# An attention and expert layer on one core: a gate of 17 steps, expert tiles weighed partly on GpSimd, tasks and loads in a new order

## What was changed

The gate picks its two experts from the shifted logits instead of from the probabilities, in 17 steps instead of 22, and needs the exponentials only at step 12. ScalarE no longer weighs expert tiles: it copies them raw from ring A, and GpSimd weighs them in SBUF at the start of mix; VectorE still weighs those of ring D. One more tile (e2b) moves to ring A, several tasks move by some slots. split0 stands ahead of mix2 and mix3. In the last bodies the expert tiles are regrouped, the output of the last batch is stored in one piece, and GpSimd waits for the second normalised tile before mix2. The loads of the first k are shared between two queues.

```diff
-WARM_FIRST, WARM_LAST = 40, 14
-GATE_STEPS = 22
+WARM_FIRST, WARM_LAST = 40, 10
+GATE_STEPS = 17
+MIX_STEPS = 5
...
-    (26, "xn2_t", -1, "A"), (27, "k", 2, "A"), (30, "logits", -1, "D"), (33, "e2a", -2, "D"), (36, "e2b", -2, "D"),
-    (38, "ctx0", 0, "D"), (41, "rows3", 0, "A"), (44, "e3a", -2, "D"), (47, "e3b", -2, "A"), (53, "rows0", 1, "A"),
-    (57, "e0a", -1, "D"), (60, "e0b", -1, "A"),
+    (26, "xn2_t", -1, "A"), (27, "k", 2, "A"), (30, "logits", -1, "D"), (33, "e2a", -2, "D"), (36, "e2b", -2, "A"),
+    (38, "ctx0", 0, "D"), (41, "rows3", 0, "A"), (47, "e3a", -2, "D"), (51, "e3b", -2, "A"), (55, "rows0", 1, "A"),
+    (59, "e0a", -1, "D"), (63, "e0b", -1, "A"),
...
-LAST_BODY = {"e1a": 1, "e1b": 1, "e2a": 2, "e2b": 2, "e3a": 7, "e3b": 7}
-
-LAST_BATCH = {"e1b": "e2a", "e2a": "e1b"}
+LAST_BODY = {"e1a": 1, "e1b": 1, "e2a": 2, "e2b": 2, "e3a": 17, "e3b": 17}
+
+LAST_BATCH = {"e1b": "e2a", "e2a": "e3a", "e2b": "e1b", "e3a": "e2b"}
...
-GATE_AT, GATE_EXP_AT, GATE_ON_AT = 31, 33, 35
-POOL_ORDER = ("split1", "biases", "x_bias", "mix1", "norm", "split2", "norm2", "qsplit", "ksplit", "split3", "mix2",
-              "mix3", "split0", "mix0")
+GATE_AT, GATE_EXP_AT = 31, 34
+POOL_ORDER = ("split1", "biases", "x_bias", "mix1", "norm", "split2", "norm2", "qsplit", "ksplit", "split3", "split0",
+              "mix2", "mix3", "mix0")
...
+            if b == B - 2 and name == "e3a":
+                return "A"
...
-        def weigh_operands(eng, b, name):
+        def prod_of(eng, b, name):
 
             t, half = e_of(name)
-            if t >= 2:
-                eng.wait_ge(mixed, 16 * b + 4 * (t - 1))
-            elif b > 0:
-                wait(eng, mixed, 16 * (b - 1) + 4 * (t + 3))
-            four = slice(NE // 2 * half, NE // 2 * (half + 1))
-            return e_tile(name, b)[:, :], combine_w[:, b % 2, t, four], prod[:, t % 2, four, :]
+            wait(eng, mixed, MIX_STEPS * (QT * b + t - 1))
+            return prod[:, t % 2, 4 * half:4 * half + 4, :]
...
-            load_rows(sync, 0, 0, 0)
+            load_rows(sync, 0, 0, 0, (0, 1))
+            sync.wait_ge(k_cleared[0], 2)
+            load_rows(sync, 0, 1, 0, (1,))
+            load_rows(sync, 0, 0, 0, (2,))
             load_rows(sync, 0, 0, 1)
...
                 e_taken(pool, f"e{t}a", b)
                 e_taken(pool, f"e{t}b", b)
+                pool.wait_ge(gate, GATE_STEPS * (b + 1))
+                raw = slice(4 if (f"e{t}a", b) in d_at else 0, NE)
+                pool.tensor_tensor(prod[:, t % 2, raw, :], prod[:, t % 2, raw, :],
+                                   combine_w[:, b % 2, t, raw].unsqueeze(2).to_broadcast([P, raw.stop - raw.start, P]),
+                                   ALU.mult).then_inc(mixed, 1)
+                pool.wait_ge(mixed, n + 1)
                 pool.tensor_tensor(sum4[:, :, :], prod[:, t % 2, 0:4, :], prod[:, t % 2, 4:8, :], ALU.add)\
                     .then_inc(mixed, 1)
...
                             pool.tensor_tensor(rstd2[:, :], var_eps2[:, :], neg_half[:, :], ALU.pow)\
                                 .then_inc(ln2_centred, 2)
+                            pool.wait_ge(xn2_ready, B)
...
-                    act.wait_ge(gate, GATE_STEPS * (b + 1))
-                    a_made(act, name, b)
-                    bank, w, result = weigh_operands(act, b, name)
-                    for e in range(NE // 2):
-                        last = act.activation(result[:, e, :], bank[:, P * e:P * e + P], ACT.Copy, scale=w[:, e:e + 1])
-                    last.then_inc(a_done, 1)
+                    take(b, name, prod_of(act, b, name).rearrange("p e d -> p (e d)"), bank[:, :])
...
-                        if name == "proj" and b == B - 1:
+                        if name == "e3b" and b == B - 2:
                             keep_warm(k_rows[1][:, 0, :], WARM_LAST)
```

More of the change, by code:

```diff
@@ L33 @@
 V_PITCH = 32 + HD + 1
+FAR_BELOW = -1e38
 BF16_ONES = float(np.array([0x3F803F80], np.uint32).view(np.float32)[0])
@@ L188, in build @@
         logits = sb("logits", [P, QT, TOPW])
-        g4 = sb("g4", [P, 10, QT])
-        g10 = sb("g10", [P, 10, QT, TOPW])
+        g4 = sb("g4", [P, 7, QT])
+        g10 = sb("g10", [P, 8, QT, TOPW])
         true_w = sb("true_w", [P, QT, NE])
@@ L307, in split_qk, with load_row, load_rows @@
                               ALU.subtract).then_inc(qk_split[n], 1)
[L309 to L316, removed]
+        def load_row(eng, b, n, t, high):
+            rows, part = ((q_rows[b % 2], Q_TERMS[t]), (k_rows[b % 2], K_TERMS[t]))[n]
+            eng.wait_ge(qk_split[n], 4 * b + (1, 2, 4)[part])
+            eng.dma_start(rows[t::HD, 4 * high:4 * high + 4, :], qk_parts[64 * high:64 * high + 64, n, part, :])\
+                .then_inc(rows_high if high else rows_low, 16)
+        def load_rows(eng, b, n, high, parts=(0, 1, 2)):
+            for part in parts:
+                for t in range(6):
+                    if (Q_TERMS, K_TERMS)[n][t] == part:
+                        load_row(eng, b, n, t, high)
         @block.sync
@@ L363, in _ @@
                 if 0 <= b < B:
-                    sync.wait_ge(mixed, 16 * b + (4 if b == B - 1 else 16))
+                    sync.wait_ge(mixed, MIX_STEPS * (QT * b + (1 if b == B - 1 else QT)))
                     if b == B - 1:
-                        d_taken(sync, "e2b", b)
-                        sync.dma_start(out_v[:, b, 0:3 * P], y[:, 0:3, :].rearrange("p t d -> p (t d)"))\
-                            .then_inc(y_free, 16)
                         d_taken(sync, "e3b", b)
-                        sync.dma_start(out_v[:, b, 3 * P:], y[:, 3, :]).then_inc(y_free, 16)
-                    else:
-                        sync.dma_start(out_v[:, b, :], y[:, :, :].rearrange("p t d -> p (t d)")).then_inc(y_free, 16)
+                    sync.dma_start(out_v[:, b, :], y[:, :, :].rearrange("p t d -> p (t d)")).then_inc(y_free, 16)
                 if 0 <= body + 1 < B:
                     put_max_rows(body + 1, 0)
-            sync.wait_ge(y_free, 16 * (B + 1))
+            sync.wait_ge(y_free, 16 * B)
         @block.gpsimd
@@ L435, in mix @@
             def mix(b, t):
-                n = 16 * b + 4 * t
+                n = MIX_STEPS * (QT * b + t)
                 e_taken(pool, f"e{t}a", b)
                 e_taken(pool, f"e{t}b", b)
+                pool.wait_ge(gate, GATE_STEPS * (b + 1))
[4 more added lines that the diff above has]
+                pool.wait_ge(mixed, n + 1)
                 pool.tensor_tensor(sum4[:, :, :], prod[:, t % 2, 0:4, :], prod[:, t % 2, 4:8, :], ALU.add)\
                     .then_inc(mixed, 1)
-                pool.wait_ge(mixed, n + 1)
+                pool.wait_ge(mixed, n + 2)
                 pool.tensor_tensor(sum2[:, :, :], sum4[:, 0:2, :], sum4[:, 2:4, :], ALU.add).then_inc(mixed, 1)
-                pool.wait_ge(mixed, n + 2)
+                pool.wait_ge(mixed, n + 3)
                 pool.tensor_tensor(sum1[:, :], sum2[:, 0, :], sum2[:, 1, :], ALU.add).then_inc(mixed, 1)
-                pool.wait_ge(mixed, n + 3)
+                pool.wait_ge(mixed, n + 4)
                 if t == 0:
@@ L579, in _ @@
                             act.wait_ge(k_cleared[0], 2)
-                            load_rows(act, 0, 1, 0)
+                            load_rows(act, 0, 1, 0, (0, 2))
                             load_rows(act, 0, 1, 1)
@@ L656, in take_task @@
                     dve.wait_ge(xb_ready, b + 1)
-                    wait(dve, mixed, 16 * (b - 1))
+                    wait(dve, mixed, MIX_STEPS * QT * (b - 1))
                     V.scalar_tensor_tensor(
@@ L667, in take_task, with last_sums @@
                 else:
+                    t, half = e_of(name)
                     dve.wait_ge(gate, GATE_STEPS * (b + 1))
[L669 to L673, removed]
+                    V.tensor_tensor(prod_of(dve, b, name), bank[:, :].rearrange("p (e d) -> p e d", e=4),
+                                    combine_w[:, b % 2, t, 4 * half:4 * half + 4].unsqueeze(2).to_broadcast([P, 4, P]),
+                                    ALU.mult).then_inc(d_done, 1)
+            def last_sums(half):
                 b = B - 1
                 for e in range(4 * half, 4 * half + 4):
-                    for t in tokens:
+                    for t in range(1, QT):
                         at = d_at[f"e{t}{'ab'[half]}", b]
@@ L698, in gate_step @@
                     d_taken(dve, "logits", b)
-                elif k == 2:
-                    dve.wait_ge(gate_exp, b + 1)
+                    step = V.reduce_max(g4[:, 0, :], logits[:, :, :], AX_X, negate=True)
                 else:
                     dve.wait_ge(gate, n + k)
-                if k == 0:
-                    step = V.reduce_max(g4[:, 0, :], logits[:, :, :], AX_X, negate=True)
-                elif k == 1:
+                if k == 1:
                     wait(dve, gate_exp, b)
@@ L708, in gate_step @@
                 elif k == 2:
```

(56 more changed lines are left out.)

## What the kernel has to compute

```python
q, k, v = (split_heads(tlin(layernorm(x), w, s, b)) for w, s, b in ...)
attn = softmax(einsum('bhqd,bhkd->bhqk', q, k) / sqrt(8))
x = x + tlin(merge(einsum('bhqk,bhkd->bhqd', attn, v)), w_o, s_o, b_o)
t = layernorm(x).reshape(-1, 128)
probs = softmax(t @ gate_w.T + gate_b)              # 10 columns
weights, selected = top_k(probs, 2)
true_w = weights * (selected < 8)
norm_w = true_w / where(true_w.sum(-1) > 0, true_w.sum(-1), 1)
combine_w = einsum('tk,tke->te', norm_w, one_hot(selected, 10))[:, :8]
expert_out = einsum('td,edh->teh', t, expert_w) + expert_b
x = x + einsum('te,teh->th', combine_w, expert_out)
```

## Where the time went without the edit

| what | before |
|---|---|
| time, median of 3 runs | 535.21 us (533.76 to 537.75) |
| profiled execution: its own time / span | 533.79 us / 532.0 us |
| PE (TensorE) busy | 469.9 us, 88% |
| DVE (VectorE) busy | 439.5 us, 83% |
| ACT (ScalarE) busy | 348.1 us, 65% |
| POOL (GpSimd) busy | 245.0 us, 46% |
| from 121 to 457 us: PE, DVE, ACT, POOL busy of 56 us | 51 to 53, 48 to 50, 38 to 42, 19 to 28 us |
| mean granted TensorE clock, share of full speed | 0.966 |

### Its profile

The page is one execution under the profiler, slowest core; times in us unless marked ns, Lnnn a source line. Parts: engine busy times, 40 slices in busy tenths (PEclk is TensorE's granted clock), DMA queues, the critical chain, the costliest instruction groups (busy, mean ns, idle before and its releaser), DMA issues.

```text
span 532.0 us, 8536 instructions
## 1 busy us (share of the span) xinstructions
PE 469.9 (88%) x2806; PEld 149.4 (28%) x2806; DVE 439.5 (83%) x962; ACT 348.1 (65%) x704; POOL 245.0 (46%) x388
## 2 busy tenths in 40 slices
PE   6489988989999989997999979998899979998866
PEld 4122222322233213331232212332232212332342
DVE  6899799989898989899798977979789988962247
ACT  3036788787776667676777667776677668777311
POOL 7669511460457237562358226563332225222552
PEclk9577999999999999999999989999999999999978
DMA  7311001200120002100120002100120000000001
GB/s 253 109 41 57 28 2 57 73 0 4 51 77 1 2 23 86 43 0 23 46 82 2 1 22 65 64 1 1 43 83 26 2 21 1 3 4 21 0 2 38
DMA packets 19636, 19.38 MB, mean 36 GB/s; under 512 B 3845, under 2 KB 17285, under 8 KB 19593
## 3 DMA queue, kind: packets, MB, share of 16 engines
q1 hardware_dynamic: 18632, 18.06, 10.3%
q10 hardware_dynamic: 960, 0.79, 0.4%
HBM read 3.23 MB, written 2.10 MB: 10 GB/s over the span
## 4 chain that ended last, share of the span: by engine, by line
PE 58%; DVE 20%; ACT 11%; POOL 5%; issue 5%; DMA 0%; POOLq 0%; ACTq 0%; DVEq 0%
PE pv_bank L870 18%; PE a_bank L846 12%; DVE neg_max L632 11%; PE d_bank L929 6%; ACT probs L566 5%; PE d_bank L857 4%; ACT prod L554 4%; PE a_bank L929 4%; PE a_bank L896 3%; PE d_bank L916 2%; PE d_bank L925 2%; PE d_bank L900 1%; PE d_bank L931 1%; DVE prod L670 1%; POOL sum L440 1%
## 5 line engine op out<-in xcount | busy, mean ns | idle before, releaser
L632 DVE TENSOR_REDUCE neg_max<-d_bank 128x1 f32<-128x512 f32 x512 | 331.0, 682 | 46.8 <-PE d_bank L857 44.6
L566 ACT ACTIVATE probs<-a_bank 128x512 f32<-128x512 f32 x512 | 278.2, 599 | 89.3 <-PE a_bank L846 88.7
L846 PE MATMUL a_bank<-q_rows,k_rows 64*128 64x512 bf16 x512 | 169.5, 389 | 23.7 <-ACT prod L554 11.4
L857 PE MATMUL d_bank<-k_rows,q_rows 64*128 64x512 bf16 x512 | 175.3, 397 | 9.9 <-DMA k_rows<-qk_parts 8.0
L870 PE MATMUL pv_bank<-probs,v_ones 128*32 128x512 f32 x1024 | 138.2, 612 | 0.0
L440 POOL TENSOR_TENSOR sum<-prod 128x512 f32<-128x512 f32 x29 | 36.9, 1273 | 147.3 <-ACT prod L554 126.6
L846 PEld LDWEIGHTS a_bank<-q_rows,k_rows 64*128 64x128 bf16 x512 | 37.5, 93 | 201.0 <-ACT probs L566 125.6
L857 PEld LDWEIGHTS d_bank<-k_rows,q_rows 64*128 64x128 bf16 x512 | 37.7, 94 | 31.3 <-DVE neg_max L632 21.8
L929 PE MATMUL d_bank<-w_exp,xn_t 128*128 128x512 f32 x82 | 45.2, 633 | 0.0
L670 DVE TENSOR_TENSOR prod<-d_bank,combine_w 128x512 f32<-128x512 f32 x35 | 24.1, 689 | 24.2 <-PE d_bank L931 18.0
L554 ACT ACTIVATE prod<-a_bank,combine_w 128x128 f32<-128x128 f32 x92 | 26.2, 370 | 24.7 <-PE a_bank L931 7.6
(11 more groups left out here) (121 smaller groups left out, 460.0 us busy)
## 6 DMA issues: line engine op xcount, KB each, us to landing
q_rows<-qk_parts SPq DMA_DIRECT2D x96, 64.0 KB, 2.1
k_rows<-qk_parts SPq DMA_DIRECT2D x84, 64.0 KB, 2.1
x_all<-x SPq DMA_DIRECT2D x8, 256.0 KB, 6.2
layer_out<-y SPq DMA_DIRECT2D x7, 256.0 KB, 2.0
k_rows<-qk_parts ACTq DMA_DIRECT2D x12, 64.0 KB, 2.1
w_exp<-experts SPq DMA_DIRECT2D x1, 512.0 KB
q_rows<-max_rows SPq DMA_DIRECT2D x32, 16.0 KB
q_rows<-zero_rows SPq DMA_DIRECT2D x6, 64.0 KB
```

The costliest lines, as they stand in the source:

```text
L566: act.activation(probs[:, a % NPROBS, :], a_tile("st", a)[:, :], ACT.Exp).then_inc(a_done, 1)
L632: V.reduce_max(neg_max[:, n % 2, t, c:c + 1], d_tile("s", u)[:, :], AX_X, negate=True)\
L846: T_.matmul(a_tile("st", a)[:, :], k_rows[b % 2][strip, pair, keys], q_rows[b % 2][strip, pair, :], start=True, stop=True).then_inc(a_fill ...
L857: T_.matmul(d_tile("s", u)[:, :], q_rows[b % 2][strip, pair, queries], k_rows[b % 2][strip, pair, :], start=True, stop=True).then_inc(d_fi ...
```

## Timing with the edit

Run time went down by 2.8%.

The changed kernel takes 520.28 us (519.15 to 521.24, 4 runs) where the kernel before took 534.49 us on the same chip: a ratio of 0.9723, 95% interval 0.9673 to 0.9774, so 14.2 us or 2.8% less. The forecast was 521.0 us.

What follows compares the result with a forecast made beforehand. The prediction took TensorE, busy 88% of the span, as the bound and its idle time in the bodies as what can be won. Terms of 8 + 5 + 1.5, about 14.5 us off 535.2, gave 521.0 us, range 512.0 to 530.0.

Steps and rivals of the forecast that it cites:

- TensorE's idle time, not VectorE's load, is what can be won: In the eight bodies: TensorE, busiest at 88% of the span against VectorE's 83%, idles, and that idle time can be won.
- the 1.7 us a body that were forecast: VectorE in each body: one weighing and five gate steps fewer save about 1.7 us of 49.
- The order gives 8 us: GpSimd's queue in the bodies: split0 ahead of mix2 takes back 8 us of TensorE's 9.7 us wait for split maxima.
- The six recorded waits: TensorE's waits behind GpSimd's split of the maxima, 9.7 us in all, of which 8 us were counted as gain.
- Copies instead of weighings give 5 us: Ring A in the bodies: ScalarE's copies remove about half of TensorE's 11.4 us wait for expert tiles, some 5 us.
- the first term: The gain from putting split0 ahead of mix2 in GpSimd's queue, forecast at 8 us.
- The two terms: In the bodies: split0 ahead of mix2, 8 us, and ScalarE copying instead of weighing expert tiles, some 5 us.
- the other split, the one due by slot 9: split1 in every body: if GpSimd's longer mix0 delayed it past slot 9, old waits would move; part of an about-540-us case.
- 1.27 was forecast: GpSimd in the bodies: a 128x512 operation costs 1.27 us, with four or more per body.
- The end gives 1.5 us, and the shorter gate nothing: Kernel's end: ctx_t freed from e3 gives about 1.5 us; the gate's 1.4 us not counted, as mix2 and mix3 store first.
- Its first part: Kernel's end: e3 no longer stands ahead of ctx_t, whose copy waited for 1.14 us of weighing; about 1.5 us gained.
- the three terms: Order 8 us, copies instead of weighings 5 us, the end 1.5 us; about 14.5 us off in sum.

Runs made afterwards that it cites:

- e3: Not a run: expert-tile tasks e3a and e3b; in the last but one batch at slot 7 with the old end, slot 17 in the changed kernel.

## Looking back

### Why the prediction was right in size and where it was wrong

The main cause of the measured gain is the order of GpSimd's queue. The bf16 split of the next batch's first maxima stood behind a mix that waited for the last expert tile, and TensorE, which takes its instructions in order, stood still 1.9 us in each of five bodies for the transpose of those maxima. With the split moved ahead of the two mixes and nothing else changed, the kernel takes 522.98 us against 534.33 (ratio 0.9773, 0.9744 to 0.9802): 11.4 of the 14.2 us.

**TensorE's idle time, not VectorE's load, is what can be won.** Right in the main. The gate of 17 steps alone took 11 us of work from VectorE and left the time at 1.0009 of before. In its trace the body in which TensorE's clock stayed up was half a microsecond shorter (60.1 against 60.7 us); three others ran partly at half clock, where before one did, and took 61.7 to 61.9 us. VectorE's relief was also larger than the 1.7 us a body that were forecast: 2.3 us (439.5 to 421.2 us over eight bodies in the whole change).

**The order gives 8 us.** The mechanism was right and the term too small: 11.4 us were measured. The six recorded waits added up to 9.7 us, and I took a discount on them for work that would wait elsewhere. None came due: a body shortened from 60.7 to 58.7 us, with a wait of 1.9 us removed. The prediction also put at nothing what a stop can do to TensorE's clock. In the trace of before the granted clock fell to half behind one of the five stops, and that body took 62.2 instead of 60.7 us; with the order put right it stayed at 1.00 in the four bodies measured.

**Copies instead of weighings give 5 us.** Right, but only behind the first term. With the order put right the new weighing brought another 5.3 us (522.98 to 517.72 us), and TensorE's wait for these tiles fell from 11.4 to 2.8 us. In the old order the same new weighing made the kernel slower, 538.39 us (ratio 1.0053): GpSimd's longer mix delayed the split, the late transposes went from 9.7 to 15.1 us, and the clock fell around the stop in four bodies instead of one. The two terms don't simply add; the order is what makes the added work on GpSimd free. The prediction named GpSimd's extra work but looked for its danger only at the other split, the one due by slot 9, which in the changed kernel is in time. A weighing cost GpSimd 1.04 us, where 1.27 was forecast.

**The end gives 1.5 us, and the shorter gate nothing.** This is the step that failed. Its first part held: from the last ctx_raw copy to the second residual took 6.5 us before and 4.9 us after, since e3 no longer stands ahead of ctx_t. From there to the end it took 24.6 us before and 28.5 us after. Some 2.3 us were gained up to the logits, on the second normalisation among others; TensorE's granted clock in this stretch was 1.00, and 0.80 before. Then the gate took 7.9 instead of 5.7 us with five steps fewer, because mix2 and mix3 of the last but one batch now run on GpSimd beside it. With GpSimd held until the gate was done, the gate took 4.1 us. This agrees with the Trainium skill, "GPSIMD Engine Reference", Specifications, which says that GpSimd shares its SBUF interfaces with VectorE and that VectorE instructions with two SBUF inputs contend with it.

From the gate's end to the end of the last sums it then took 11.0 instead of 7.4 us. VectorE first waited 0.9 us for the store of the last but one batch. Then, with three tokens at a time, six tiles had to pass through a ring of four banks, and VectorE waited 3.6 us for TensorE to refill it; TensorE had waited 5.1 us for VectorE to free a bank and then ran at half clock. So the end cost 2.4 us where I had 1.5 us of gain. With the old end put back the kernel took 518.36 us, and the end 31.3 instead of 33.5 us in the trace; as times, 518.36 and 520.28 us are not told apart.

**The sum.** 521.0 us was forecast (the three terms give 520.7) and 520.3 came. That it fits so closely is luck, because two errors cancel: the bodies gained 16.8 us instead of 13, the end lost 2.4 instead of gaining 1.5. Order and weighing together account for it (517.72 us), and the rest of the change gained nothing that the times show. In the traces the bodies of the whole change are 0.4 us shorter than with those two alone. With those two alone TensorE also waited 2.2 us, in five waits, for the DMA that brings the maxima's rows, and 0.3 us in the whole change: about 0.4 us a body, which fits in size. Whether the tile moved to ring A, the moved slots, the gate or the one multiplication too many (the kernel with those two alone weighs one tile twice) makes the difference was not tried.

### What to carry to other kernels

Before work is moved to an engine that is half idle, read what stands behind that work in its queue and which busy engine waits for it: a queue's order can cost more than its load, and the same move that was worth 5 us behind the right order lost 3 to 4 us behind the wrong one. When a regrouping lets an engine hold more tiles at a time, count the banks. At the end of a kernel, where nothing hides a chain of small VectorE operations, GpSimd's work beside it has a price. Keeping GpSimd quiet pays only if its result isn't due next: here, held back, it halved the gate's time, and the kernel took 527.3 us in the one run made, since the sums then waited 11.45 us for the store.

### What the hardware showed

- A VectorE step of 128x40 with two SBUF tensors took 0.20 us alone and up to 1.82 us while GpSimd worked; it ended within about 0.1 us of the GpSimd operation. The Trainium skill, "Trainium Architecture — The Big Picture", What this means for kernel authors, calls the port pair that the two share an exclusive lock, "not a bandwidth split"; the trace agrees, 1.82 us beside an operation of 1.90.
- After its wait of 5.1 us for a bank, TensorE ran the two f32 matmuls of the next expert tile in 2.08 us instead of 1.02, and those of the tile behind it in 1.91. Of these stretches of the changed kernel (stretch and length, busy time of each engine, granted clock, DMA share, GB/s) the last is the one behind the wait: its granted clock is half of full speed, 1.2 instead of 2.4 GHz.

```profile
495.00:502.70 7.70, 7.57 (x26) 3.68 (x26) 6.09 (x13) 1.37 (x3) 7.15 (x9) 1.00 0.00 0
502.70:507.77 5.07, 0.00 (x1) 0.00 (x0) 3.97 (x17) 0.00 (x0) 3.61 (x4) 0.83 0.13 52
507.77:512.20 4.43, 4.43 (x6) 1.48 (x6) 1.07 (x4) 0.00 (x0) 1.47 (x3) 0.50 0.00 0
```

The wait for a bank thus cost its own length and then about a microsecond for each of the two tiles behind it. With the old end put back TensorE waited 0.5 us at that place and the next tile took 1.12 us.

- A stop of TensorE in a body was followed by the same fall in some bodies and not in others. In the kernel before it came behind one of the five stops of 1.91 us, the one shown here (the stop, then the two stretches behind it, granted clock 1.00, 0.56 and 0.99):

```profile
309.31:311.22 1.91, 0.00 (x1) 0.03 (x2) 1.84 (x6) 0.90 (x2) 1.53 (x6) 1.00 0.11 44
311.22:315.00 3.78, 3.78 (x20) 0.64 (x20) 1.47 (x4) 1.66 (x4) 0.00 (x0) 0.56 0.17 56
315.00:319.00 4.00, 4.00 (x21) 1.16 (x20) 3.64 (x6) 2.63 (x5) 0.00 (x0) 0.99 0.00 0
```

In the kernels without these stops no body of the four measured had its mean clock below 1.00.
